# A causal and a masked attention block: the maxima run seven slots ahead instead of eight, and are transposed a slot later

## The chip, the cores and the metric

One Trainium2 chip, one of its cores. The metric is the time of the program on the device in microseconds (us), the median of three runs. TensorE is PE in the profile, VectorE is DVE, ScalarE is ACT, GpSimd is POOL, and SyncE is SP; an engine's name with a small q behind it means its queue, which issues transfers.

## The reference, cut to what matters

```python
def _L0_attn_ref(x, Wq, bq, Wk, bk, Wv, bv, Wo, bo):      # 8 sequences of 512 tokens, 16 heads of 8
    q = x @ Wq.T + bq; k = x @ Wk.T + bk; v = x @ Wv.T + bv
    scores = jnp.einsum('bhqd,bhkd->bhqk', q, k) / jnp.sqrt(jnp.float32(HEAD_DIM))
    scores = jnp.where(tril mask, scores, NEG)
    attn = jax.nn.softmax(scores, axis=-1)
    return (heads joined: attn @ v) @ Wo.T + bo

def _L0_ffn_ref(x, g_info, W_qkv, W_proj, b_proj):        # again 16 heads of 8, not causal
    sim = mean over heads of cos(q, g), scaled to 0..1 over all tokens
    pos = sim > 0.9                                      # two classes of tokens
    x_pos, x_neg = attention over the keys of one class, and of the other (5 first keys are in both)
    return (each token's own class; the 5 first tokens get the mean of both) @ W_proj + b_proj

x = x + _layernorm(_L0_attn_ref(_layernorm(x), ...))
x = x + _layernorm(_L0_ffn_ref(_layernorm(x), ...))
```

(The long lines are told in words here.) Everything is float32.

## The kernel before, in words

The kernel has two phases, one for each attention; `phase(tag, causal)` writes both. In each, a batch of 512 tokens has four *quads* of four heads. A *turn* handles two batches, so 8 quads (`STEPS`), numbered m = 0 to 7; there are four turns (`TURNS`): `first`, two in a loop (`middle`), and `last`, with `ahead` in front and `after` behind.

A quad needs two passes over its scores. The first pass makes scores with the queries on the partitions (kind `"S"`, lines 672 to 693, into the `work` banks of PSUM), and VectorE takes the maximum of each row (L953, tile `nm`). GpSimd splits the maxima into three bfloat16 parts (L1127 to L1137, tile `nms`, signal `split`), TensorE transposes them (kind `"mT"`, L699), ScalarE copies the result to SBUF (L867), and a small transfer puts the three rows into `qpad`, beside the queries, where they act as extra rows of the contraction. In phase 1 ScalarE issues this transfer (`send_max`, L837), in phase 2 SyncE does (L1271). The second pass makes the scores with the keys on the partitions and the maxima subtracted (kind `"ST"`, L710 and L716, into a ring of three `st` banks); its first tile of a quad waits for that transfer (`max_row`, L703 to L705). ScalarE takes the exponential (L853, tile `E`), GpSimd zeroes what lies above the diagonal in phase 1 (L1112, signal `tri_done`), and TensorE multiplies by the values (kind `"PV"`, L735 and L744).

The second pass of a quad has four *slots*, one for each block of 128 keys (kb = 0 to 3). In phase 1 the first slot has four exponentials of 512 columns, the second four of 384, the third two, the fourth one, because of the causal triangle. The first pass of a quad has 11 *uses* of a bank in phase 1 (`score_uses`: uses 0 to 3 are 512 keys for one head, 4 to 7 are 384, 8 and 9 are 256 for two heads, 10 is 128 for four) and 8 in phase 2. Each use of phase 1 also adds the mask of 128 columns per head (L691). The uses come in four groups (`MAXIMA_AT`: uses 0 to 2, 3 to 5, 6 and 7, 8 to 10 in phase 1; two each in phase 2), one group to a slot, two quads ahead of the exponentials.

The order of all work is written out by `turn_steps`, slot by slot, and by `ahead_steps` for what comes before the first slot. Every engine walks through the same list and picks its part, in order. Beside the attention itself a slot holds pieces of the work on neighbouring batches: the norms (`y_stats`, `xn`), `xT`, `q`, `k`, `tok`, the six `split` pieces of q and k with their stores to `q_scr` and `k_scr`, `oT` and `y`, and `OT`, which ends a quad. In phase 1 a slot's maxima and its other work are interleaved by share (lines 224 to 229); in phase 2 `spread` does that by a small table of costs. The step `"load"` stands in the slots 0 and 16 of a turn: SyncE then reads the next batch's rows into `qpad` and `kk` (L599, L603 in phase 1; L612 in phase 2).

On ScalarE in phase 1 the transfer of the maxima is not issued right behind the copy. The code keeps it as `late` and issues it behind the next exponential:

```python
                                if late:
                                    send_max(part, late)
                                    late = None
```

All lists wait on semaphores, and within an engine nothing overtakes: a step that waits holds all steps behind it.

Of the kernel before, what the change touches and what calls it, by code (L numbers as in the profile page):

```python
# [23 lines left out]
B, S, D, H, HD = 8, 512, 128, 16, 8  # L24
REG = 5
NB = S // 128
# [15 lines left out]
STEPS = 2 * QUADS  # L42
# [23 lines left out]
def score_uses(causal):  # L66

    if not causal:
        return [(i, [e, 2 + e], S) for i in range(NB) for e in range(2)]
    return ([(3, [g], 512) for g in range(4)] + [(2, [g], 384) for g in range(4)]  # L70
            + [(1, [0, 1], 256), (1, [2, 3], 256), (0, [0, 1, 2, 3], 128)])


def exp_uses(causal, kb):

    if not causal:
        return [([h], S) for h in (0, 2, 1, 3)]
    queries = S - 128 * kb
    together = min(4, 512 // queries)
    return [(range(h, h + together), queries) for h in range(0, 4, together)]  # L80
# [20 lines left out]
def posted(first):  # L101
# [38 lines left out]
MAXIMA_AT = {False: [range(2 * kb, 2 * kb + 2) for kb in range(NB)],  # L140
             True: [range(0, 3), range(3, 6), range(6, 8), range(8, 11)]}
# [10 lines left out]
def work_of(pieces, batch, two, slot=None):  # L152
    return [Step(k, batch=batch, two=two) for k, at in pieces if slot is None or at == slot]
# [16 lines left out]
def spread(maxima, others, causal):  # L170

    steps, left, spent = [], list(maxima), 0.0
    total = sum(pe_work(o, causal) for o in others)
    for o in others:
        work = pe_work(o, causal)
        while left and (len(maxima) - len(left)) * total <= (spent + work / 2) * len(maxima):
            steps.append(left.pop(0))
        steps.append(o)
        spent += work
    return steps + left  # L180


LAG = {True: 1, False: 2}


def turn_steps(causal, first, last):

    steps = []

    load_at = {2 if causal and first else 0: 1, 16: 2}  # L190
    for m in range(STEPS):
        for kb in range(NB):
            slot = 4 * m + kb
            lag = LAG[causal]
            load, lay = ([Step(kind, batch=load_at[at])] if at in load_at and not (last and load_at[at] == 2) else []
                         for kind, at in (("load", slot), ("lay", slot + 1 - lag)))
            steps += load

            others = [Step("ST", m, kb, use=n) for n in range(len(exp_uses(causal, kb)))]
            lag = LAG[causal]  # L200
            if slot >= lag or not first:
                values = [Step("PV", (slot - lag) // 4, (slot - lag) % 4, use=n) for n in range(1 if causal else 2)]
                if causal:
                    others += values
                else:
                    others = others[0:2] + values[0:1] + others[2:4] + values[1:2]
            maxima = [] if last and m + 2 >= STEPS else [Step("S", m + 2, use=n) for n in MAXIMA_AT[causal][kb]]
            others += lay
            if kb == 1 and not (last and m + 1 == STEPS):
                others.append(Step("mT", m + 1))  # L210
            if kb == 2 and (m > 0 or not first):
                others.append(Step("OT", m - 1))
            if causal and not first:
                others += work_of(PREP2_EVEN, -2, True, slot + SLOTS)
            if causal and not last:
                others += work_of(PREP1_EVEN, 2, False, slot)
            if not first:
                others += work_of(POST_ODD, -1, True, slot) + (work_of(PREP2_ODD, -1, True, slot) if causal else [])
            if causal and not last:
                others += work_of(PREP1_ODD, 3, False, slot)  # L220
            if not causal:
                others += work_of(NEG_EVEN, 0, True, slot) + work_of(NEG_ODD, 1, True, slot)
            others += work_of(POST_EVEN, 0, True, slot) + (work_of(PREP2_EVEN, 0, True, slot) if causal else [])
            if causal:
                slots = [o for o in others if o.kind in ("ST", "PV")]
                placed = [(n / len(maxima), 0, n) for n in range(len(maxima))] + [((n + 0.5) / len(slots), 1, n)
                                                                                 for n in range(len(slots))]
                steps += [(maxima, slots)[which][n] for _, which, n in sorted(placed)]
                steps += [o for o in others if o.kind not in ("ST", "PV")]
            else:  # L230
                steps += spread(maxima, others, causal)
    return steps


def ahead_steps(causal):

    steps = []
    if causal:
        steps = [Step(k) for k, _ in PREP1_EVEN if k not in SPLITS] + [Step(k) for k in SPLITS]
    steps += [Step("load", batch=0), Step("lay", batch=0)]  # L240
    steps += work_of([(k, at) for k, at in PREP1_ODD if at < 22], 1, False) if causal else []
    between = work_of([(k, at) for k, at in PREP1_ODD if at >= 22], 1, False) if causal else []
    n_uses = len(score_uses(causal))
    for n in range(2 * n_uses):
        steps.append(Step("S", n // n_uses, use=n % n_uses))
        steps += between[n // 2:n // 2 + 1] if n % 2 == 0 else []
        if n == n_uses + 3:
            steps.append(Step("mT", 0))
    return steps


def after_steps(causal):

    steps = [Step("PV", -1, kb, use=n) for kb in range(NB - LAG[causal], NB) for n in range(1 if causal else 2)]
    steps.append(Step("OT", -1))
# [123 lines left out]
def build(nc, x, near, rows, tri, far, reg_tables, out):  # L379
    with ExitStack() as ctx:  # L380
# [236 lines left out]
        def phase(tag, causal):  # L617
# [3 lines left out]

            zero = dict.fromkeys(SIGNALS, 0)
            ahead = Part(ahead_steps(causal), causal, zero, dict.fromkeys(RINGS, 0))
            first = Part(turn_steps(causal, True, False), causal, ahead.after(), ahead.rings, [ahead])
            middle = Part(turn_steps(causal, False, False), causal, first.after(), first.rings, [first])
            middle.tails.append(middle)

            middle_end = {k: middle.start[k] + (TURNS - 2) * middle.total[k] for k in SIGNALS}
            last = Part(turn_steps(causal, False, True), causal, middle_end, first.rings, [middle])
            after = Part(after_steps(causal), causal, last.after(), last.rings, [last])  # L630

# [13 lines left out]
            with nc.Block() as block:  # L645
# [185 lines left out]
                def _(act):  # L831
# [8 lines left out]
                    def part_work(part):  # L840
                        up, thru = part.upto, part.through
                        late = None
                        for step in part.steps:
# [3 lines left out]
                            if kind == "ST":  # L847
                                heads, queries = exp_uses(causal, kb)[step.use]
                                if step.use == 0:
                                    act.wait_ge(g["pv_done"], up("pv_done", step) - 3 + LAG[causal])  # L850
                                act.wait_ge(g["st_ready"], thru("st_ready", step))
# [475 lines left out]
```

## Time and profile before

| what | us |
|---|---|
| median of three runs | 972.36 |
| the three runs | 972.36, 970.45, 976.28 |
| the profiled execution | 980.54 |
| its span, first to last instruction | 978.8 |
| busy in it: TensorE | 788.2 (81%) |
| VectorE | 723.2 (74%) |
| ScalarE | 596.9 (61%) |
| GpSimd | 323.0 (33%) |

The profile was taken on one further execution, so its own time stands apart from the median. Phase 1 runs to about 503 us of the span, phase 2 from 545 us on; between them lie the classes of the tokens. The mean granted clock of TensorE was 0.924 of full speed; it was at half speed mostly before 60 us, between the phases, and at the end.

### The profile page before, as it was taken

The page shows a single profiled execution, that of the slowest core. Times are in us where ns is not written, and L with a number is a line of the kernel's source. Part 1 is how long each engine was busy: PE and PEld are TensorE (multiplying, and loading weights), DVE is VectorE, ACT ScalarE, POOL GpSimd, SP SyncE. Part 2 cuts the span into 40 slices and gives each one's busy share as a digit, 9 for nine tenths or more (in the row PEclk, how much of TensorE's full clock was granted, in tenths as well). Part 3 has the DMA queues.
Part 4 walks back from the last instruction along what each step waited for, and adds up shares of the span by engine and source line. Part 5 has one row for each costly group of instructions (what it writes and reads, how often), then busy time and mean ns, then how long its engine had stood idle before and what let it go on. Part 6 is the DMA issues. An engine that isn't in the chain of part 4 may idle for free. (4 is left out here: it accounts for less than half of the span.)

```text
span 978.8 us, 22404 instructions
## 1 busy us (share of the span) xinstructions
PE 788.2 (81%) x6789; PEld 357.6 (37%) x6789; DVE 723.2 (74%) x1374; ACT 596.9 (61%) x1161; POOL 323.0 (33%) x623
## 2 busy tenths in 40 slices
PE   2088998888888888889743289999998799999994
PEld 1044554444444444445322023333333233333332
DVE  3175777796868878596636589898979599899952
ACT  1135776566666666657532067777777578777882
POOL 3234544455444545545342010131313031313120
PEclk9579999999999999999886569999999799999997
DMA  4422512425233242502043030303030203030000
GB/s 128 116 75 72 129 27 60 115 67 125 61 79 85 58 123 67 124 9 58 10 94 97 15 72 3 73 13 73 14 73 13 73 12 74 13 73 13 3 13 11
DMA packets 52014, 59.14 MB, mean 60 GB/s; under 512 B 9062, under 2 KB 43830, under 8 KB 51894
## 3 DMA queue, kind: packets, MB, share of 16 engines
q1 hardware_dynamic: 51420, 57.31, 23.7%
q8 instruction: 62, 1.02, 0.5%
q14 instruction: 52, 0.43, 0.2%
q10 hardware_dynamic: 480, 0.39, 0.1%
HBM read 29.48 MB, written 27.30 MB: 58 GB/s over the span
## 5 line engine op out<-in xcount | busy, mean ns | idle before, releaser
L953 DVE TENSOR_REDUCE nm<-work 128x2 f32<-128x1024 f32 (+4 forms) x608 | 504.7, 878 | 109.3 <-PE work L691 62.7
L853 ACT ACTIVATE E<-st 128x512 f32<-128x512 f32 (+1 forms) x864 | 445.4, 585 | 166.1 <-PE st L710 87.7
L735 PE MATMUL pv<-E,vpad 128*32 128x256 f32 x2048 | 166.2, 398 | 2.3 <-ACT E L853 0.6
L689 PE MATMUL work<-kk,qpad 98*128 98x256 bf16 (+3 forms) x512 | 139.2, 311 | 29.8 <-DMA kk<-k_scr 15.4
L682 PE MATMUL work<-kk,qpad 50*128 50x512 bf16 x512 | 118.0, 410 | 34.3 <-DVE nm L953 19.6
L716 PE MATMUL st<-qpad,kk 101*128 101x256 bf16 (+3 forms) x512 | 120.3, 308 | 24.9 <-DMA qpad<-mT 14.8
L1112 POOL TENSOR_SCALAR_AFFINE_SELECT E<-E 128x512 f32<-128x512 f32 x128 | 81.8, 639 | 157.0 <-ACT E L853 156.6
L710 PE MATMUL st<-qpad,kk 53*128 53x512 bf16 x512 | 126.3, 393 | 6.1 <-DMA qpad<-mT 4.1
L744 PE MATMUL pv<-E,vpad 128*32 128x512 f32 (+3 forms) x1024 | 98.2, 456 | 11.3 <-POOL E L1112 8.8
L691 PE MATMUL work<-tri_sb,id 128*128 128x128 bf16 x512 | 99.4, 224 | 0.0
L1127 POOL CAST nms<-nm 128x16 bf16<-128x16 f32 x64 | 13.0, 204 | 210.2 <-DVE nm L953 210.2
L1100 POOL TENSOR_TENSOR rstd<-rstd,mhalf 128x4 f32<-128x4 f32 x32 | 32.5, 1016 | 147.0 <-DVE rstd L933 144.0
L689 PEld LDWEIGHTS work<-kk,qpad 98*128 98x128 bf16 x512 | 50.9, 100 | 72.9 <-DVE nm L953 27.9
L735 PEld LDWEIGHTS pv<-E,vpad 128*32 128x32 f32 x2048 | 41.0, 109 | 85.4 <-issue 51.9
L710 PEld LDWEIGHTS st<-qpad,kk 53*128 53x128 bf16 x512 | 41.9, 94 | 69.2 <-issue 18.8
L716 PEld LDWEIGHTS st<-qpad,kk 101*128 101x128 bf16 x512 | 41.7, 99 | 62.4 <-ACT E L853 22.3
L682 PEld LDWEIGHTS work<-kk,qpad 50*128 50x128 bf16 x512 | 25.2, 94 | 99.0 <-DVE nm L953 50.0
L691 PEld LDWEIGHTS work<-tri_sb,id 128*128 128x128 bf16 x512 | 51.6, 101 | 19.9 <-issue 11.0
L777 PE MATMUL work<-near_sb,xn 128*128 128x128 f32 x64 | 11.8, 313 | 46.5 <-DVE xn L1039 39.1
L862 ACT COPY oT<-pv 128x512 f32<-128x512 f32 x64 | 39.0, 610 | 4.0 <-PE pv L735 2.1
L1176 POOL TENSOR_TENSOR parts<-res,parts 128x512 bf16<-128x512 f32 x32 | 36.9, 1155 | 5.2 <-ACT parts L899 5.2
L867 ACT COPY mT<-st 12x512 bf16<-12x512 bf16 x32 | 18.2, 569 | 31.1 <-PE st L699 31.1
(134 smaller groups left out, 862.3 us busy)
## 6 DMA issues: line engine op xcount, KB each, us to landing
q_scr<-parts SPq DMA_DIRECT2D x192, 64.0 KB, 2.0
k_scr<-parts SPq DMA_DIRECT2D x192, 64.0 KB, 2.0
qpad<-q_scr SPq DMA_DIRECT2D x64, 192.0 KB, 4.2
kk<-k_scr SPq DMA_DIRECT2D x16, 384.0 KB, 6.6
kk<-k_scr SPq DMA_DIRECT2D x32, 192.0 KB, 5.1
x_all<-x SPq DMA_DIRECT2D x8, 256.0 KB, 5.7
out<-x_all SPq DMA_DIRECT2D x8, 256.0 KB, 2.4
qpad<-mT SPq DMA_DIRECT2D x64, 6.0 KB
```

Source lines behind the costliest of these rows:

```text
L682: mm = nc.tensor.matmul(bank[:, k, :], qrow[r:r + MAX_ROW2, par, p, i * 128:(i + 1) * 128], krow[r:r + MAX_ROW2, par, p, :], start=True, s ...
L689: mm = nc.tensor.matmul(o, qpad[0:MAX_ROW, par, c, h, i * 128:(i + 1) * 128], kk[0:MAX_ROW, par, p * S:p * S + keys], start=True, stop=False)
L691: mm = nc.tensor.matmul(o[:, keys - 128:keys], id16[:], tri_sb[:], start=False, stop=True)
L710: nc.tensor.matmul(bank, krow[r:r + ROWS2, par, p, kb * 128:(kb + 1) * 128], qrow[r:r + ROWS2, par, p, :], start=True, stop=True).then_inc ...
L716: mm = nc.tensor.matmul(bank[:, a * queries:(a + 1) * queries], kk[0:ROWS, par, p * S + kb * 128:p * S + (kb + 1) * 128], qpad[0:ROWS, par ...
L735: mm = nc.tensor.matmul(pv[32 * h:32 * h + VW, cut], vpad[:, par, kb, 4 * c + h, :], E[:, kb, h, cut], start=(kb == 0 and step.use == 0), ...
L744: mm = nc.tensor.matmul(pv[32 * h:32 * h + VW, lo:S], vpad[:, par, kb, 4 * c + h, :], E[:, kb, h, 0:S - lo], start=(kb == 0), stop=(kb == ...
L853: nc.scalar.activation(E[:, kb, heads[0]:heads[-1] + 1, 0:queries], src, ACT.Exp, scale=SCALE).then_inc(g["exp_done"], 1)
L862: nc.scalar.copy(oT[:, m % 2, :], pv[:]).then_inc(g["pv_read"], 1)
L953: nc.vector.tensor_reduce(dst, src, AX.X, ALU.max, negate=True).then_inc(g["max_done"], 1)
L1112: nc.gpsimd.affine_select(out=diag, in_=diag, compare_op=ALU.is_ge, fill=0.0, base=0, pattern=[[0, 4], [1, 128]], channel_multiplier=-1).t ...
L1176: nc.gpsimd.tensor_tensor(parts[:, k, 2, :], res[:, k, :], parts[:, k, 0, :], ALU.subtract).then_inc(g[name], 1)
```

## The change

`LEAD = 7` replaces the fixed distance of eight slots. The group that is computed in a slot is the one that belongs to the slot seven further on, so the first slot of quad m holds the last group of quad m+1, and the other three hold the first three groups of quad m+2. The transposes of quad m+1 go from the end of the second slot into the third one, behind its first two score tiles, and in phase 1 they are now among the steps that are interleaved with the maxima. `ahead_steps` makes seven groups instead of eight, and sets the first transposes after the 15th use in phase 1, as before, and after the 10th instead of the 12th in phase 2.

```diff
+LEAD = 7
...
-            maxima = [] if last and m + 2 >= STEPS else [Step("S", m + 2, use=n) for n in MAXIMA_AT[causal][kb]]
+            ahead, group = divmod(slot + LEAD, NB)
+            maxima = [] if last and ahead >= STEPS else [Step("S", ahead, use=n) for n in MAXIMA_AT[causal][group]]
             others += lay
-            if kb == 1 and not (last and m + 1 == STEPS):
-                others.append(Step("mT", m + 1))
+            if kb == 2 and not (last and m + 1 == STEPS):
+                others.insert(2, Step("mT", m + 1))
...
-                slots = [o for o in others if o.kind in ("ST", "PV")]
+                slots = [o for o in others if o.kind in ("ST", "PV", "mT")]
...
-                steps += [o for o in others if o.kind not in ("ST", "PV")]
+                steps += [o for o in others if o.kind not in ("ST", "PV", "mT")]
...
-    for n in range(2 * n_uses):
-        steps.append(Step("S", n // n_uses, use=n % n_uses))
-        steps += between[n // 2:n // 2 + 1] if n % 2 == 0 else []
-        if n == n_uses + 3:
+    uses = [(g // NB, n) for g in range(LEAD) for n in MAXIMA_AT[causal][g % NB]]
+    for k, (m, n) in enumerate(uses):
+        steps.append(Step("S", m, use=n))
+        steps += between[k // 2:k // 2 + 1] if k % 2 == 0 else []
+        if k == n_uses + (3 if causal else 1):
             steps.append(Step("mT", 0))
```

Four lines are added above them, so every line of the kernel from `phase` on has a number higher by four in the changed kernel.

**First place: ScalarE, phase 1, from the second slot's exponentials of a quad to the first slot of the next.** The exponentials of 128x384 are the second slot's, the two of 128x2x256 the third's, 128x4x128 the fourth's. Before:

```order
L853 ACTIVATE E<-st 128x384 x4
L867 COPY mT<-work 12x512
L853 ACTIVATE E<-st 128x2x256
L837 DMA qpad<-mT 3x4x512
L853 ACTIVATE E<-st 128x2x256
L853 ACTIVATE E<-st 128x4x128
L853 ACTIVATE E<-st 128x512 x4
```

And in the changed kernel:

```order
L857 ACTIVATE E<-st 128x384 x4
L857 ACTIVATE E<-st 128x2x256 x2
L871 COPY mT<-work 12x512
L857 ACTIVATE E<-st 128x4x128
L841 DMA qpad<-mT 3x4x512
L857 ACTIVATE E<-st 128x512 x4
```

The copy moves behind both exponentials of the third slot, and the transfer moves from behind the first of them to behind the fourth slot's only one.

**Second place: TensorE, phase 1, from the fourth slot's score tile of a quad on.** `work<-kk,qpad` are uses of the first pass (L689), `work<-tri_sb,id` their mask, `st<-qpad,kk` score tiles of the second pass. Before, that tile, use 9 for its two heads and the first of the four heads of use 10:

```order
L716 MATMUL st<-qpad,kk 128x128 x4
L689 MATMUL work<-kk,qpad 128x256
L691 MATMUL work<-tri_sb,id 128x128
L689 MATMUL work<-kk,qpad 128x256
L691 MATMUL work<-tri_sb,id 128x128
L689 MATMUL work<-kk,qpad 128x128
L691 MATMUL work<-tri_sb,id 128x128
```

And in the changed kernel, from the fourth slot's tile to the next quad's first two:

```order
L720 MATMUL st<-qpad,kk 128x128 x4
L693 MATMUL work<-kk,qpad 128x384
L695 MATMUL work<-tri_sb,id 128x128
L748 MATMUL pv<-E,vpad 32x256 x4
L786 MATMUL work<-xT,near_sb 128x512
L693 MATMUL work<-kk,qpad 128x256
L695 MATMUL work<-tri_sb,id 128x128
L693 MATMUL work<-kk,qpad 128x256
L695 MATMUL work<-tri_sb,id 128x128
L720 MATMUL st<-qpad,kk 128x512 x2
```

Uses 9 and 10 (and 0, which stood ahead of the next quad's first tile) have left this stretch; use 7 and use 8 stand in it.

**Third place: TensorE, phase 2, around the transposes of the maxima (`st<-id,nms`), from a value matmul of the second slot on.** Before:

```order
L735 MATMUL pv<-E,vpad 32x256 x4
L699 MATMUL st<-id,nms 12x128 x4
L682 MATMUL work<-kk,qpad 128x512 x2
L710 MATMUL st<-qpad,kk 128x512 x2
L735 MATMUL pv<-E,vpad 32x256 x4
```

And in the changed kernel:

```order
L739 MATMUL pv<-E,vpad 32x256 x4
L686 MATMUL work<-kk,qpad 128x512 x2
L714 MATMUL st<-qpad,kk 128x512 x2
L703 MATMUL st<-id,nms 12x128 x4
L739 MATMUL pv<-E,vpad 32x256 x4
```

The transposes move behind a use of the first pass and two score tiles.

## Rows read from the trace of the kernel before

**Rows 1.** The table of stretches, phase 1 and one turn of phase 2: busy us
```profile
core 0: us, PE busy (x) PEld busy (x) DVE busy (x) ACT busy (x) POOL busy (x), PEclk, DMA share, GB/s
68.80:484.40 415.60, 361.44 (x3021) 193.61 (x3019) 313.63 (x756) 263.00 (x511) 202.78 (x366) 0.97 0.30 76
...
569.00:663.60 94.60, 90.54 (x848) 31.10 (x844) 86.10 (x106) 75.36 (x149) 15.96 (x51) 0.95 0.19 40
```
**Rows 2.** What TensorE waited for, 60 to 490 us: total us, times, longest
```profile
PE st L716 <- DMA qpad<-mT: 14.8, 6, 3.7
PE work L689 <- DVE nm L953: 10.1, 15, 1.5
PE st L716 <- ACT E L853: 10.0, 27, 0.6
PE pv L744 <- POOL E L1112: 7.9, 8, 3.0
PE work L777 <- DVE nm L953: 7.4, 7, 1.5
```
**Rows 3.** The same view, 568 to 948 us
```profile
PE work L682 <- DVE nm L953: 12.5, 15, 1.3
```
**Rows 4.** Timeline, a quad of phase 1: start, duration, instruction, [idle before <-releaser]
```profile
145.31 0.60 ACT L853 ACTIVATE E<-st 128x512 f32<-128x512 f32 x1
145.41 0.75 ACTq L837 DMA_DIRECT2D qpad<-mT  x1
...
147.21 0.39 PE L716 MATMUL st<-qpad,kk 101*128 101x128 bf16 x4
...
147.69 0.60 ACT L853 ACTIVATE E<-st 128x512 f32<-128x512 f32 x1 [0.89 <-PE st L716]
...
148.46 0.28 PE L689 MATMUL work<-kk,qpad 98*128 98x256 bf16 x1 [0.87 <-DVE nm L953]
...
150.07 0.39 PE L689 MATMUL work<-kk,qpad 98*128 98x512 bf16 x1
...
150.35 0.60 PE L716 MATMUL st<-qpad,kk 101*128 101x512 bf16 x2
```
**Rows 5.** DMA issues: KB each, median us from issue to landing
```profile
q_scr<-parts SPq DMA_DIRECT2D x192, 64.0 KB, 2.0
...
m_scr<-rowsT SPq DMA_DIRECT2D x1, 40.0 KB, 1.8
```
**Rows 6.** Timeline, the last quad of phase 1
```profile
481.29 0.74 ACTq L837 DMA_DIRECT2D qpad<-mT  x1
...
484.39 0.82 PE L716 MATMUL st<-qpad,kk 101*128 101x512 bf16 x3
```
**Rows 7.** Timeline, a quad of phase 1 in which q and k are made
```profile
160.81 0.39 PE L716 MATMUL st<-qpad,kk 101*128 101x128 bf16 x4
...
161.87 0.59 ACT L853 ACTIVATE E<-st 128x512 f32<-128x512 f32 x1
...
163.75 0.59 PE L716 MATMUL st<-qpad,kk 101*128 101x512 bf16 x2
```
**Rows 8.** Timeline, a quad of phase 1 with a load
```profile
173.10 0.77 ACTq L837 DMA_DIRECT2D qpad<-mT  x1
...
173.42 0.38 SPq L603 DMA_DIRECT2D kk<-k_scr  x1
...
180.77 0.60 PE L716 MATMUL st<-qpad,kk 101*128 101x512 bf16 x2 [3.66 <-DMA qpad<-mT]
```
**Rows 9.** Timeline, two quads of phase 2
```profile
585.94 1.43 SPq L1271 DMA_DIRECT2D qpad<-mT  x2
...
590.55 0.38 PE L710 MATMUL st<-qpad,kk 53*128 53x512 bf16 x2
...
713.19 0.20 POOL L1137 CAST nms<-nmr 128x16 bf16<-128x16 f32 x1 [0.17 <-POOL nmr L1134]
...
715.24 0.39 PE L699 MATMUL st<-id,nms 128*12 128x128 bf16 x4
```
**Rows 10.** Timeline, the start of phase 2
```profile
562.47 0.21 POOL L1129 TENSOR_TENSOR nmr<-nm,nms 128x16 f32<-128x16 f32 x1 [7.08 <-issue]
```

More of the change, by code:

```diff
@@ L243, in ahead_steps @@
     n_uses = len(score_uses(causal))
-    for n in range(2 * n_uses):
-        steps.append(Step("S", n // n_uses, use=n % n_uses))
-        steps += between[n // 2:n // 2 + 1] if n % 2 == 0 else []
-        if n == n_uses + 3:
+    uses = [(g // NB, n) for g in range(LEAD) for n in MAXIMA_AT[causal][g % NB]]
[3 more added lines that the diff above has]
+        if k == n_uses + (3 if causal else 1):
             steps.append(Step("mT", 0))
+    assert len(between) <= (len(uses) + 1) // 2
     return steps
```

## The prediction

> **Reading.** I read the table of stretches first [rows 1]. In phase 1 (68.8 to 484.4 us) TensorE is busy for 361 of 416 us, VectorE for 314, ScalarE for 263; in one turn of phase 2 TensorE has 90.5 of 94.6 and VectorE 86.1. So TensorE's program order sets the pace in both phases, with VectorE close behind in phase 2. Next I read what TensorE waits for. In phase 1 five waits matter [rows 2]: 14.8 us for the transfer of the maxima into `qpad` (6 times), 10.1 for a reduction that holds a `work` bank, 10.0 for an exponential (27 times: the fourth score tile of a quad needs the bank of the first), 7.9 for GpSimd's diagonal mask, 7.4 for a bank ahead of the normed rows' transposes. In phase 2 the largest is 12.5 [rows 3].
>
> Then I followed one quad of phase 1 in the order of time [rows 4]. ScalarE issues the maxima's transfer at 145.41, in the third slot. TensorE starts the fourth slot's score tile at 147.21, ScalarE its exponential at 147.69, and the next quad's first score tile, which needs the transfer, starts at 150.35. The transfer has 4.9 us. This is the cover that the change touches.
>
> **What moves.** The number of instructions hardly changes; three things move.
>
> *1. The transfer is issued a slot later (phase 1).* ScalarE holds it back until it has started the exponential after the copy of `mT`. That was the first of the third slot's two; it is now the fourth slot's only one (the first place of the order shows it). It follows the start of that exponential by 0.1 (145.31, 145.41). How long a 12 KB transfer takes from issue to landing is in no row. The nearest are 64 KB stores at 2.0 us and a 40 KB one at 1.8 [rows 5]; the transfer is smaller, so 1.8 is my lower end, and the upper one is 3.1, the time from an issue at 481.29 to a tile at 484.39 that didn't wait for it [rows 6]. I take 2.0. From the fourth slot's tile to the next quad's first one the chain then is 0.48 (to the exponential) + 0.1 + 2.0 + 0.07 (to TensorE) = 2.65 us. Where `q` and `k` are made in that quad, ScalarE's bias and cast stand in front of the exponential: 160.81 to 161.87 is 1.06 [rows 7], and the chain is 3.2.
> Today these stretches are 3.14 with 0.87 of waiting, so 2.27 of work, in the one quad, and 2.94 in the other. The new order takes work out of them besides (see 2), so the chain decides everywhere. The change is -0.5 where a reduction made TensorE wait in the stretch, +0.4 where none did, +0.3 in `q`/`k` quads; a mean of +0.2 over the 25 quads without a load: **+5 us**.
>
> *2. Score uses leave the short stretch and enter the long one (phase 1).* Between the fourth slot's tile and the next quad's first one stood uses 9, 10 and the next 0; now 7 and 8 stand there. In columns, those of the mask included, 768 + 1,024 + 640 against 512 + 768, so 1,152 fewer. 640 columns take 0.28 us (150.07 to 150.35), hence 0.5 per quad. They now stand between the first and the fourth slot's tiles, where TensorE is the bound; in the short stretch the room stays empty, since TensorE works in order and stands before the score tile. 31 quads x 0.5 = **+15.5 us**.
> Against it: uses 8 to 10 make the first slot 600 columns, 0.26 us, longer ahead of its fourth score tile, where the wait is 10.0 / 27 = 0.37. 27 x 0.26 = **-7 us**. Of the 7.4 us of bank waits I take half away, because VectorE catches up while TensorE stands: **-4 us**.
>
> *3. The split of the maxima waits for use 10 in the first slot.* GpSimd's five small operations now wait for a reduction of that slot, and the first slot's diagonal mask is queued behind them; the value matmul of the second slot needs it. Today that wait is 7.9 us in 8 times, 1.0 each. Where `tok` lies between there is room; where only `oT` lies there (two quads of eight) there may now be too little. Four more waits of 1.0: **+4 us** (ends: 0, and 1.0 in all 31).
>
> *Quads with a load (6).* The transfer is issued at 173.10 among the loads of 1.2 MB, whose last issue is at 173.42, and TensorE waits 3.66 us for it, until 180.77 [rows 8]. So the drained backlog releases it. Issued 2 to 3 us later it has a few 64 KB stores more ahead of it: 0 to 1.5 us each; I take 0.3, near the lower end, because the loads are most of the backlog: **+2 us**.
> The Trainium skill's page "DMA: Bandwidth & Descriptors" (Queues, rings and completion order) says that every DMA engine takes turns between the queue rows it has work for, packet by packet. By that the transfer would be through in about its own 2 us, and these quads would cost what the others do, +0.2 instead of +0.3 each; the trace disagrees, with 7.6 us from issue to use. The same page's rules for kernel authors ask to issue a transfer early and to wait late, which speaks against this change; the sum by it is the one above.
>
> *Phase 2.* The transfer is SyncE's and follows the copy at once. In a quiet quad it is issued at 585.94 and the next quad's first tile starts at 590.55 without a wait [rows 9]; the pair of issues takes 1.43, so 1.2 us are spare with 2.0 for the landing. The copy moves behind two exponentials, about 1 us: covered, barely. Without the cover it would be 1 us in each of 31 quads. The split ends at 713.39 and the transposes start at 715.24, 1.85 later; the split now starts a slot later (94.6 / 32 = 3.0 us), the transposes 1 us later, so the slack is spent to within 0.1: **+1 us**.
>
> *Starts.* Each phase begins with one group fewer: phase 1 gains about **1 us**. In phase 2 GpSimd stands still for 7.08 us inside the first split, until 562.47 [rows 10], and four uses follow the transposes in either order: no gain there.
>
> **Sum:** 5 + 15.5 - 7 - 4 + 4 + 2 + 1 - 1 = +15.5 us. The profiled execution took 980.5 us (span 978.8 and 1.7 around it), 8.2 above the median of the three runs, 972.4. By its own time the changed kernel would take 996; against the median the difference gives **988 us**. About 0.5% (5 us) is what a measurement of this kernel can tell from no change.
>
> **Rivals.**
> *A, the balance wins (faster).* The first slot had the most exponentials and three long uses, the fourth one tile and three uses; the new order spreads them. If the transfer lands so soon that the short stretch stays bound by TensorE's own work, term 1 goes, the 0.5 us of term 2 merely changes place, and -7, -4 and +2 stay: 963 us. The point is a landing within about 1.1 us of the issue (1.8 of work is left in the stretch, 0.65 of it is gone before). For it: the waits it removes are there. Against it: no transfer in the rows lands in less than 1.8.
> *B, it evens out (same).* Terms 1 and 2 are met by the long stretch's own waits (7.9, 10.0, 7.4), because ScalarE, VectorE and GpSimd catch up while TensorE stands: 0 to +5 us, 972 to 977.
> *C, the split comes too late in phase 2 (slower still).* If it isn't done when TensorE reaches the transposes, all tiles behind them wait; 0.5 us in 30 quads makes 1003 us. It decides when the split falls more than 0.1 further behind. For it: VectorE is 91% busy there. Against it: where VectorE is late, TensorE's next use waits for it too, and the transposes with it.
>
> **Chances.** The forecast 0.52, A 0.12, B 0.16, C 0.20. The range for 8 in 10 takes in transfers of 1.8 to 3.1 us and a load term of 0 to 9, and reaches to B and C: 972 to 1004. Faster by over 0.5%: 0.12; within: 0.16; slower: 0.72.
>
> **What would show it.** Right: the score tiles' wait for `qpad<-mT` comes in nearly all quads of phase 1, 0.5 to 1.2 us each, over 30 us in all instead of 14.8; the fourth tile's wait for the exponential nearly goes; phase 2 is as long as before within 3 us. Wrong: phase 1 isn't longer (A, B), or phase 2 takes most of the loss (C), or the transfer is covered in quiet quads.

## The result and the profile after

The changed kernel took 1039.5 us (median of 4 runs, 1036.3 to 1044.9), the kernel before 974.3 (median of 4, 970.5 to 977.9): a ratio of 1.066, with a 95% interval of 1.061 to 1.070. The forecast was 988, in a range of 972 to 1004. The profiled execution took 1040.8 us, its span is 1039.0.

The page of the changed kernel, busy time of the engines and the granted clock in 40 slices:

```profile
PE 816.5 (79%) x6789; PEld 357.3 (34%) x6789; DVE 715.0 (69%) x1374; ACT 596.3 (57%) x1161; POOL 323.8 (31%) x623
...
PEclk9578999899999899999876579999898889898986
```

TensorE issues as many matmuls as before, yet is busy for 816.5 us instead of 788.2. VectorE and ScalarE are busy for a little less than before, GpSimd for 0.8 us more. So there is more in this result than waiting.

The table of stretches of the changed kernel, from the first score tile to the last one of phase 1 and of phase 2, then two neighbouring quads of phase 2:

```profile
core 0: us, PE busy (x) PEld busy (x) DVE busy (x) ACT busy (x) POOL busy (x), PEclk, DMA share, GB/s
69.10:523.20 454.10, 383.45 (x3080) 199.35 (x3081) 307.75 (x764) 263.47 (x523) 208.63 (x371) 0.95 0.27 69
599.00:1019.60 420.60, 378.70 (x3446) 130.30 (x3442) 334.99 (x445) 306.42 (x595) 75.27 (x204) 0.91 0.14 35
720.00:733.00 13.00, 9.88 (x102) 3.32 (x94) 12.31 (x15) 9.90 (x20) 5.55 (x10) 0.97 0.08 24
733.00:746.00 13.00, 12.87 (x89) 4.54 (x90) 6.65 (x8) 7.32 (x14) 1.03 (x5) 0.63 0.00 1
```

And the same stretches of the kernel before:

```profile
68.80:492.80 424.00, 368.22 (x3069) 196.38 (x3068) 316.25 (x765) 268.77 (x523) 206.29 (x371) 0.98 0.29 74
569.00:959.90 390.90, 363.74 (x3442) 132.29 (x3438) 331.88 (x443) 301.73 (x595) 77.47 (x204) 0.97 0.16 37
```

Each phase is 30 us longer, and in each about half of that is standing and half is TensorE's own work. Phase 1: 454.1 - 424.0 = 30.1, of which busy 383.5 - 368.2 = 15.2 and idle the other 14.9. Phase 2: 420.6 - 390.9 = 29.7, busy 15.0 and idle 14.7. The granted clock (PEclk, the column behind GpSimd's) is 0.95 instead of 0.98 and 0.91 instead of 0.97. The last two rows of the first table show where it goes: a quad in which TensorE is idle for 3.1 of 13 us, and behind it one that gets a clock of 0.63, so much of it at 1.2 GHz instead of 2.4.

What TensorE waited for, over the whole changed kernel:

```profile
engine line waited for: us in total, times, longest us
PE st L720 <- DMA qpad<-mT: 43.3, 31, 5.5
...
PE st L714 <- DMA qpad<-mT: 16.4, 8, 3.5
...
PE work L757 <- DVE nm L957: 9.3, 8, 1.8
...
PE pv L748 <- issue: 7.2, 8, 1.8
...
PE pv L748 <- POOL E L1116: 4.7, 6, 1.2
...
PE st L720 <- ACT E L857: 3.2, 8, 0.8
```

L720 is the score tile of phase 1, L714 that of phase 2. In phase 1 the wait for the transfer has gone from 6 times to 31 and from 14.8 us to 43.3 [rows 2]; the wait of the fourth tile for the exponential from 10.0 to 3.2. In phase 2, where the prediction had the transfer covered, TensorE now waits for it 16.4 us in 8 times. Before it was 4.1 in 4:

```profile
PE st L710 <- DMA qpad<-mT: 4.1, 4, 1.6
```

Two timelines show the two kinds. A quad of phase 1, which answers to the one of [rows 4]:

```profile
150.35 0.75 ACTq L841 DMA_DIRECT2D qpad<-mT  x1
...
152.46 0.61 PE L720 MATMUL st<-qpad,kk 101*128 101x512 bf16 x2 [0.47 <-DMA qpad<-mT]
```

From issue to tile 2.11 us, and TensorE stands at the end of it. In the quads without `q` and `k` work it stands for 1.0 to 1.2 there. A quad of phase 2:

```profile
724.13 0.20 POOL L1141 CAST nms<-nmr 128x16 bf16<-128x16 f32 x1 [0.17 <-POOL nmr L1138]
...
725.66 0.56 ACT L871 COPY mT<-st 12x512 bf16<-12x512 bf16 x1
...
728.09 1.27 POOL L1167 TENSOR_TENSOR x_all<-x_all,y_sb 128x512 f32 x1 [0.21 <-POOL y_sb L1163]
...
729.67 0.44 SPq L1281 DMA_DIRECT2D out<-x_all  x1
730.32 1.50 SPq L1275 DMA_DIRECT2D qpad<-mT  x2
...
733.05 0.74 PE L714 MATMUL st<-qpad,kk 53*128 53x512 bf16 x2 [2.49 <-DMA qpad<-mT]
```

The copy is done at 726.22, but the transfer is issued at 730.32, 4.1 us later. Ahead of it on SyncE's queue stands a store of the output (`x_new1`, in the second slot of the quads 2 and 6 of a turn, in the first turn only in quad 6: seven in the phase), and that store waits for GpSimd's addition, done at 729.36. In the order before, the transfer stood at the end of the second slot and was ahead of the store. Moving it into the third slot put it behind, and the second slot's store became a gate for the next quad's exponentials.

### The profile page after: what moved, and what is told of

Read it like the earlier page. It is cut to its first block and busy times, and to the rows that moved or that the text cites. A ratio compares the mean times of both kernels' runs of the same rounds, so it can differ in the third digit from the quotient of the medians.

```text
span 1039.0 us, 22402 instructions
## 1 busy us (share of the span) xinstructions
PE 816.5 (79%) x6789; PEld 357.3 (34%) x6789; DVE 715.0 (69%) x1374; ACT 596.3 (57%) x1161; POOL 323.8 (31%) x623
## 5 line engine op out<-in xcount | busy, mean ns | idle before, releaser
L957 DVE TENSOR_REDUCE nm<-work 128x2 f32<-128x1024 f32 (+4 forms) x608 | 509.9, 880 | 161.0 <-PE work L695 96.9
L739 PE MATMUL pv<-E,vpad 128*32 128x256 f32 x2048 | 177.0, 419 | 1.8 <-ACT E L857 0.6
L720 PE MATMUL st<-qpad,kk 101*128 101x256 bf16 (+3 forms) x512 | 125.2, 318 | 46.6 <-DMA qpad<-mT 43.3
L693 PE MATMUL work<-kk,qpad 98*128 98x256 bf16 (+3 forms) x512 | 145.4, 317 | 19.0 <-DMA kk<-k_scr 15.7
L714 PE MATMUL st<-qpad,kk 53*128 53x512 bf16 x512 | 129.6, 412 | 21.2 <-DMA qpad<-mT 16.4
L686 PE MATMUL work<-kk,qpad 50*128 50x512 bf16 x512 | 120.7, 419 | 27.9 <-DVE nm L957 18.3
L1116 POOL TENSOR_SCALAR_AFFINE_SELECT E<-E 128x512 f32<-128x512 f32 x128 | 84.2, 658 | 92.1 <-ACT E L857 91.8
L695 PE MATMUL work<-tri_sb,id 128*128 128x128 bf16 x512 | 105.4, 230 | 0.0
L739 PEld LDWEIGHTS pv<-E,vpad 128*32 128x32 f32 x2048 | 42.8, 111 | 83.4 <-issue 54.5
L720 PEld LDWEIGHTS st<-qpad,kk 101*128 101x128 bf16 x512 | 41.8, 101 | 81.0 <-DMA qpad<-mT 43.0
L714 PEld LDWEIGHTS st<-qpad,kk 53*128 53x128 bf16 x512 | 40.1, 95 | 79.4 <-ACT E L857 31.0
L695 PEld LDWEIGHTS work<-tri_sb,id 128*128 128x128 bf16 x512 | 53.2, 104 | 25.2 <-issue 14.7
L781 PE MATMUL work<-near_sb,xn 128*128 128x128 f32 x64 | 12.3, 323 | 39.5 <-DVE xn L1043 39.5
L748 PEld LDWEIGHTS pv<-E,vpad 128*32 128x32 f32 x1024 | 21.2, 110 | 47.3 <-issue 36.2
```

Of the source, the lines that this page charges most:

```text
L686: mm = nc.tensor.matmul(bank[:, k, :], qrow[r:r + MAX_ROW2, par, p, i * 128:(i + 1) * 128], krow[r:r + MAX_ROW2, par, p, :], start=True, s ...
L693: mm = nc.tensor.matmul(o, qpad[0:MAX_ROW, par, c, h, i * 128:(i + 1) * 128], kk[0:MAX_ROW, par, p * S:p * S + keys], start=True, stop=False)
L695: mm = nc.tensor.matmul(o[:, keys - 128:keys], id16[:], tri_sb[:], start=False, stop=True)
L714: nc.tensor.matmul(bank, krow[r:r + ROWS2, par, p, kb * 128:(kb + 1) * 128], qrow[r:r + ROWS2, par, p, :], start=True, stop=True).then_inc ...
L720: mm = nc.tensor.matmul(bank[:, a * queries:(a + 1) * queries], kk[0:ROWS, par, p * S + kb * 128:p * S + (kb + 1) * 128], qpad[0:ROWS, par ...
L739: mm = nc.tensor.matmul(pv[32 * h:32 * h + VW, cut], vpad[:, par, kb, 4 * c + h, :], E[:, kb, h, cut], start=(kb == 0 and step.use == 0), ...
```

## The experiments

The theory after reading this: (1) in phase 1 the transfer's own 2 us decide every quad; (2) in phase 2 the loss is the store's place on SyncE's queue; (3) each of these waits costs about as much again by the clock. The rivals: the loss comes from seven slots as such (maxima later, VectorE and GpSimd behind), and the busier TensorE is contention or chance.

### Which phase

```diff
-LEAD = 7
+LEAD = {True: 7, False: 8}      # e1: by causal, so phase 1 changed, phase 2 as before
+LEAD = {True: 8, False: 7}      # e2: the other way round
```

The transposes' place goes with it, by phase. 

> The change in phase 1 alone; phase 2 keeps the lead of eight slots and the old place of the transposes. Theory T (two separate late transfers, one in each phase, each about half of the loss): 1004 us, 30 above before, first to last score tile of phase 1 454 us against 424, phase 2's 391 as before. Rival L (phase 2 carries the loss, phase 1 only 15 as predicted): 989 us. Rival U (the chip's clock ran lower in that series for its own reasons): within 5 us of before.

> The change in phase 2 alone. Theory T: 1004 us, phase 2 some 420 us against 391, eight waits for qpad<-mT of 2 to 3.5 us, where SyncE's store of the output stands before the transfer; phase 1 as before. Rival L: 1025 us. Rival U: within 5 us of before.

Measured: e1 1008.0 us, 1.034 of before (1.026 to 1.041); e2 1005.6 us, 1.032 (1.024 to 1.040). The product is 1.067, the full change 1.066: two losses of about equal size, each in its own phase. The changed phase has the same length in each as in the full change (454.3 and 420.7 us).

### The two halves of the edit

e3 has seven slots with the transposes at the end of the second slot, as before; e4 has eight slots with the transposes in the third.

```diff
-            if kb == 2 and not (last and m + 1 == STEPS):
-                others.insert(2, Step("mT", m + 1))
+            if kb == 1 and not (last and m + 1 == STEPS):     # e3
+                others.append(Step("mT", m + 1))
...
-LEAD = 7
+LEAD = 8                                                      # e4, with the new place
```

> Lead of seven slots in both phases, but the transposes stay at the end of the second slot. Both late transfers are gone (ScalarE sends behind the third slot's first exponential, SyncE sends ahead of the output's store), the uses stand where the change puts them. Theory T (the transfers carry all of it): 970 to 985 us, waits for qpad<-mT as before (15 and 4 us). Rival S (with the transposes early, the split of the maxima, which the change makes a slot later, isn't ready): TensorE waits for GpSimd's nms, 0.5 us or more in most quads, 990 to 1010 us.

> Lead of eight slots as before, but the transposes in the third slot: only the transfers are late, the uses stand where they stood. Theory T: both losses stay, 1020 to 1040 us. In phase 1 the stretch from the fourth slot's tile to the next quad's first one holds 0.5 us more of uses than in the changed kernel, so its waits for qpad<-mT are smaller by up to 0.5 us in a quad (some 28 us instead of 43). Rival M (moving the uses is half of the loss): 1005 us or less.

Measured: e3 983.3 us, 1.006 (1.002 to 1.010); e4 996.9 us, 1.018 (1.010 to 1.025). Together they would make 1.024, and the change makes 1.066, so most of the loss is in their meeting. The theory had e4 at 1020 to 1040 and missed; the time is the one of rival M. In phase 1, e4 has 26.3 us of waiting for the transfer in 17 quads and the full change 43.3 in 31: with eight slots the short stretch still holds the longer uses and covers part of the transfer. In its profile (1002.5 us, the slowest of its four runs) phase 1 takes 439.2 us, 15 more than before, and phase 2 396.5, 6 more. In phase 2, e4 waits 8.2 us in 8 times, mostly 0.6, where the full change waits 16.4, mostly 2.0 to 2.5. The timeline of e4 shows why:

```profile
704.29 0.20 POOL L1143 CAST nms<-nmr 128x16 bf16<-128x16 f32 x1 [0.17 <-POOL nmr L1140]
...
708.08 0.56 ACT L873 COPY mT<-st 12x512 bf16<-12x512 bf16 x1
708.66 1.27 POOL L1169 TENSOR_TENSOR x_all<-x_all,y_sb 128x512 f32 x1 [0.21 <-POOL y_sb L1165]
...
710.25 0.44 SPq L1283 DMA_DIRECT2D out<-x_all  x1
710.89 1.50 SPq L1277 DMA_DIRECT2D qpad<-mT  x2
713.63 0.50 PE L716 MATMUL st<-qpad,kk 53*128 53x512 bf16 x2 [0.61 <-DMA qpad<-mT]
```

GpSimd splits the maxima, then works on `y_sb` and `x_all`, and the store waits for that. With eight slots the split is done 3.6 us ahead of the copy (704.49 to 708.08), with seven 1.3 (724.33 to 725.66); the work behind it on GpSimd shifts alike, so the addition ends 1.3 us after the copy's end in e4 and 3.1 after it in the change. Seven slots alone also have a price that the full change hides: in e3 the value matmuls of phase 1 wait 16.4 us for GpSimd's mask, instead of 7.9 [rows 2], and phase 1 takes 434.1 us in its profile against 419.8 to 426.0 in three profiles of the old order, although it waits no longer for the transfer than before (15.1 us in 6 times).

### Sending at once, and the store behind

In e5 ScalarE issues the transfer of phase 1 right behind the copy; in e6 SyncE takes the output store of phase 2 behind the maxima's transfer. e7 does both.

```diff
-                                late = step if causal else None                     # e5
+                                if causal:
+                                    send_max(part, step)
...
+                        order, held_back = [], None                                 # e6, on SyncE
+                        for step in part.steps:
+                            if step.kind == "x_new1" and not causal and part is not after:
+                                held_back = step
+                                continue
+                            order.append(step)
+                            if step.kind == "mT" and held_back:
+                                order.append(held_back)
+                                held_back = None
-                        for step in part.steps:
+                        for step in order:
```

> The changed kernel, but in phase 1 ScalarE issues the maxima's transfer right behind the copy of mT, not behind the next exponential. Theory T (in phase 1 the late issue is the cause): the waits for qpad<-mT fall from 43 us to those of the quads with a load, under 20, and the time falls by 20 to 30 us to about 1013. Rival B (the uses that changed their slot cost the time, whatever the transfer does): 1034 to 1040 us, though the waits are gone. The send makes ScalarE wait for its own copy, which may cost some 0.1 us in each quad, 3 us in all.

> The changed kernel, but in phase 2 SyncE issues the store of the output behind the maxima's transfer of that quad instead of ahead of it. Theory T (the transfer is held up by the store, which waits for GpSimd's last addition): the eight waits of 2 to 3.5 us vanish, 16.5 us of waiting, and with the granted clock back the time falls by 20 to 30 us to about 1013. Rival B (the uses and transposes that changed places cost the time): under 8 us are gained.

> The changed kernel with both places mended: in phase 1 ScalarE issues the maxima's transfer right behind their copy (this alone took the changed kernel to 1.045 of before), and in phase 2 the output store goes on SyncE's queue behind the transfer (alone 1.026). If the two losses are separate, the savings add up: 1.0655 - 0.021 - 0.039 = 1.005 of before, with phase 1 at about 442 us and phase 2 at about 386 us. If they share a cause that either mend removes, the time stays at 1.02 or above. If seven slots were good for both phases once no transfer is late, it would be below 0.99.

Measured: e5 1019.3 us, 1.045 (1.037 to 1.053); e6 1001.2 us, 1.026 (1.018 to 1.034); e7 986.7 us, 1.006 (1.004 to 1.009). The savings add up. In e5 the transfer is waited for 24.0 us in 7 times: once for 1.2 at the first tile of the phase, and 22.7 us in the six quads with a load, 8 more than in the kernel before. But phase 1 is far from mended by it. In e7 it is this:

```profile
65.30:507.50 442.20, 378.79 (x3081) 198.91 (x3082) 306.95 (x764) 261.83 (x523) 208.96 (x371) 0.95 0.28 71
```

That is 12 us less than in the change and still 18 more than before: 7.6 more of standing (63.4 against 55.8) and 10.6 more of TensorE's own work. So of phase 1's 30 us the late sending carries 11 to 20 (11.2 in e5's profile; the medians fall by 20.2 from the change to e5 and by 14.6 from e6 to e7). The rest belongs to the seven slots and the later transposes: seven slots alone made 3 to 10 us in e3 (by the medians and by the profiles). How it divides further was not tried. In phase 2 the mend is whole. e6 has the order of TensorE's instructions unchanged, and still its phase 2 is this:

```profile
601.00:986.50 385.50, 355.65 (x3446) 128.30 (x3442) 332.50 (x445) 304.41 (x595) 75.41 (x204) 0.97 0.17 38
...
PE st L716 <- DMA qpad<-mT: 3.9, 5, 1.4
```

35.1 us shorter than in the change, where the wait removed is 16.4 - 3.9 = 12.5. The other part is TensorE's busy time, 378.7 to 355.7 at the same matmuls, with a clock of 0.97 instead of 0.91. It saved 38 us by the medians, where 20 to 30 were expected. So the store was the cause in phase 2, and most of its price is TensorE's slower work. It is also 5.4 us shorter than phase 2 of the kernel before, and in e7, e9 and e11 that phase takes 380.2 to 381.7 us: the change as such is a small gain there.

### The parts worth keeping

e9 leaves phase 1 as before and has e6's phase 2. e11 is e9 with the transfer of phase 1 sent at once.

> Phase 1 as before the change, phase 2 as in the changed kernel with the output's store behind the maxima's transfer. Theory T, from the run with the store behind alone, whose phase 2 took 385.6 us against 391: 967 to 972 us, 3 to 5 faster than before. Rival N (that difference was the clock of one execution): 972 to 977 us.

> Phase 1 as in the kernel before (eight slots, transposes at the end of the second slot) but with ScalarE issuing the maxima's transfer right behind the copy; phase 2 changed, with the output store behind the maxima's transfer. Phase 2 should be 381 to 386 us again, against 391 in the kernel before. In phase 1 the transfer was hidden outside of the load quads (11.0 us in 6 waits); if those waits shrink with the earlier issue, 2 to 5 us go and the time is 0.990 to 0.995 of before; if the transfer is as late in the load quads because of SyncE's loads, phase 1 stays at 424 to 426 us and the time is 0.995; if the 0.7 us that ScalarE spends on the issue ahead of an exponential costs more than that, it is 0.998 to 1.005.

Measured: e9 973.4 us against 980.0 for the kernel before beside it, 0.995 (0.992 to 0.999). e11 963.1 us against 979.2, **0.982** (0.979 to 0.985). That beats both kernels. The rows of e11, its two phases and its wait for the transfer:

```profile
69.40:488.20 418.80, 370.71 (x3069) 197.40 (x3068) 315.99 (x765) 265.56 (x523) 206.98 (x371) 0.97 0.30 75
564.00:944.20 380.20, 353.49 (x3448) 127.95 (x3444) 332.46 (x445) 304.41 (x595) 75.66 (x204) 0.98 0.16 38
...
PE st L722 <- DMA qpad<-mT: 5.7, 5, 2.3
```

In phase 1 the wait falls from 14.8 us to 5.7, more than any branch of the expectation had. Behind the next exponential's start is later than it sounds, since ScalarE's other work and the wait for a score tile come in between: in the kernel before the issue follows the copy's end by 0.1 to 2.6 us (median of the 32 quads 0.9), in e11 by 0.1. Part of the difference between e9 and e11 may be chance: phase 1 of e9 and of e2 have one and the same order, and took 426.0 and 419.8 us in their profiles, with 376.3 and 367.5 busy. The intervals of the two ratios, from all their runs, don't overlap.

### The clock by itself

Is the lower clock a cause of the longer time or a mark of it? These kernels give TensorE matmuls whose results are overwritten, at the place where it would wait for the transfer, and leave the transfer as late as it is.

```diff
+                                    if causal:                          # e10 and e12
+                                        for _ in range(16):
+                                    if not causal and m in (3, 7):      # e13
+                                        for _ in range(32):
+                                            nc.tensor.matmul(bank[:, 0:128], id16[:], tri_sb[:], start=True, stop=True)
                                     name = "max_row%d" % (m % 2)
                                     pe.wait_ge(g[name], up(name, step))
```

e10 is the changed kernel with 16 of them in every quad of phase 1, e12 the kernel before with the same, e13 the changed kernel with 32 in eight quads of phase 2, seven of which have their transfer behind the store.

> The changed kernel, with 16 matmuls of 128 columns put ahead of the first score tile of each quad of phase 1, into the bank that the tile is about to overwrite: about 0.85 us of useless work where TensorE now stands for 1.0 us. Theory C (the idle gaps make the granted clock fall, and half of the loss is matmuls at the lower clock): half clock in phase 1 falls from some 50 us towards 27, TensorE's other work there takes 8 to 15 us less, and the time falls by 5 to 12 us although work was added. Rival D (the gaps cost only themselves, the clock has other reasons): the work is added where a gap is shorter than it, in the quads with q and k, +0.4 us in 12 quads: 1040 to 1045 us.

> The order of the kernel before with 16 matmuls of 128 columns ahead of each quad's first score tile in phase 1 (their results are overwritten): the control for the same edit in the changed kernel, where 29 us of added work left the time 4 us lower. Here 26 of 32 quads have no wait at that place. If the filling pays only because it covers gaps in which the clock is lost, this kernel gets slower by nearly the whole added work less what falls into other gaps: 1.015 to 1.03 of before. If added work in phase 1 costs little whatever the order (other engines set its pace), it is 1.000 to 1.005. If it gets faster than before, the filling itself raises the clock, and the changed kernel's result says little about its gaps.

> The changed kernel with 32 matmuls of 128 columns, some 1.7 us, ahead of the first score tile of quads 3 and 7 of each turn in phase 2, the quads whose transfer is held up by the output store and where TensorE waits 2.0 to 3.5 us; the results are overwritten, and the transfer is as late as before. If a gap costs only its own length, nothing is gained: 1.065 of the kernel before, or a little more. If the gap also costs clock in the work behind it, which in phase 2 is the 14.9 us by which TensorE's own busy time grew, a part of that comes back although no wait ends earlier: phase 2 goes from 420.6 us to 406 to 416 us, its time at half clock from 79 us to under 60, and the ratio is 1.050 to 1.060.

Measured: e10 1035.7 us, 1.059 (1.054 to 1.065); e12 984.6 us, 1.004 (0.999 to 1.008); e13 1021.9 us, 1.041 (1.035 to 1.047). e13 settles phase 2. One of its filled places, and its phase 2:

```profile
732.16 0.44 SPq L1286 DMA_DIRECT2D out<-x_all  x1
732.80 1.50 SPq L1280 DMA_DIRECT2D qpad<-mT  x2
...
732.98 1.96 PE L714 MATMUL st<-tri_sb,id 128*128 128x128 bf16 x32
...
735.46 0.47 PE L719 MATMUL st<-qpad,kk 53*128 53x512 bf16 x2 [0.52 <-DMA qpad<-mT]
```

```profile
735.40:748.40 13.00, 12.87 (x130) 4.95 (x131) 10.37 (x14) 9.82 (x20) 1.04 (x5) 1.00 0.03 9
601.30:1002.40 401.10, 373.26 (x3704) 142.59 (x3700) 333.38 (x445) 305.06 (x595) 75.41 (x204) 0.97 0.16 37
...
L714 PE MATMUL st<-tri_sb,id 128*128 128x128 bf16 x256 | 15.7, 219 | 0.0
```

The store and the transfer are as late as ever, and the tile still starts 2.7 us after the transfer's issue. Only the standing has become work, 15.7 us of it. Behind the filled place the clock is 1.00, where the changed kernel had 0.63. The phase is 19.5 us shorter (401.1 against 420.6), and TensorE's own work is 373.3 - 15.7 = 357.6 us, within 2 us of what it is in e6. The transfers are the same as in the change, so contention with them doesn't make TensorE's work longer. The gap lowers the clock, and the clock makes the 20 us. It gave back more than expected (4 to 15).

In phase 1 the same is likely but not shown as well. e10 carries 512 extra matmuls, some 31 us by the row above, and its ratio is 1.059 against 1.066, while its clock there is 0.97 instead of 0.95; the two intervals overlap, and it gave back 4 us by the medians where 5 to 12 were expected. Taking the added matmuls off their busy time says little, as the rows of neighbouring matmuls overlap: in the control e12, with the clock at 0.98 as before, it would make TensorE's own work 10 us less than before. The control's time is 5 us above before by medians, not the 15 to 30 that was expected if filling paid only in gaps: added work costs little in phase 1 in either order. Nor does the amount of standing set the clock there: e4 stands for 56.1 us in phase 1, the kernel before for 55.8, and e4 is busy for 383.1 us at a clock of 0.93. A part of phase 1's busy time is chance besides: the order before had 368, 368 and 376 us in three profiles, the changed one 382 to 385 in four.

## Why the prediction was wrong

The direction was right and the first step's mechanism held. Two steps were missing: a queue in phase 2, and the clock.

- **Term 1, the transfer decides in phase 1.** Right as a mechanism. Its landing was taken as 2.0 us; the quad above has 2.11 from issue to tile. The wait came 31 times and made 43.3 us; the 10.1 us of waiting for a reduction in the same stretch went, as this term had it.
- **Term 2, less work in the short stretch.** Right as to standing. The fourth tile's wait fell by 6.8 us (7 forecast; uses 8 to 10 are 640 columns longer than 0 to 2, not 600, which changes it by half a us). The wait of 7.4 us for a bank ahead of the normed rows' transposes (L777, now L781) is gone, but a new one for the same reductions stands ahead of the transposes that end a quad (`OT`, L757), 9.3 us in 8 times. So instead of -4 the two make about +2.
- **Term 3, the mask.** About right, though the table of waits hides it. The wait under GpSimd's name fell from 7.9 to 3.9 us in phase 1, but that of the value matmuls under `issue` rose from 2.2 to 7.2, and those end where a mask ends too, at 453.37 here:

```profile
452.73 0.64 POOL L1116 TENSOR_SCALAR_AFFINE_SELECT E<-E 128x512 f32<-128x512 f32 x1
...
453.47 1.06 PE L748 MATMUL pv<-E,vpad 128*32 128x512 f32 x8 [1.37 <-issue]
```

  With 2.4 us for an exponential, new in the change, the value matmuls wait 13.5 us instead of 10.1: +3.4, where +4 was forecast. In e3, where TensorE hardly stands at the transfer, they wait 26.4.
- **Quads with a load.** Under-sized: the waits of the six are now 1.9 to 5.5 us, 21.7 together, where they made 14.8; +2 was forecast.
- **Sum of phase 1.** The terms make +14.5, and TensorE's idle time grew by 14.9; the agreement is luck. Outside the quads with a load the transfer is waited for 21.6 us, less the 10.1 of reductions that went: +11.5, where term 1 and the moved uses of term 2 had +20.5. The bank waits are 6 above their term and the quads with a load 5 above theirs, and that makes up for it. But the phase grew by 30. The sum took TensorE's own work as fixed. It grew by 15, and no term and no rival had that. e7 shows that this isn't the late sending alone.
- **Phase 2, "The transfer is SyncE's and follows the copy at once".** This step failed. It was read from a quiet quad [rows 9], and the change moves the transfer past a store that shares the queue and waits for GpSimd. In the other quads the cover held but for one wait of 0.5. +1 was forecast; 29.7 came, of which the wait is 12.3 (16.4 against 4.1) and most of the rest the clock, and e6 takes it all away. The prediction's own test, phase 2 within 3 us, is what caught it.
- **Starts.** The first score tile of phase 1 comes at 69.05 us, 0.2 later instead of 1 sooner: small either way.
- **Rival A** asked for a landing within 1.1 us: excluded, as quiet quads have 2.1 from issue to tile. **Rival B**, that standing lets the others catch up, fell: the standing was dearer than its length. **Rival C** named phase 2 and the split. The split's lateness was indeed needed for the loss (e4 against the change), but through GpSimd's work behind it and the store, not through the transposes, whose wait for it in phase 2 is 0.7 us. By the prediction's own figures the slack was 1.85 + 1 - 3.0, so 0.1 short and not 0.1 to spare; in the quad shown, the split ends at 724.33, just ahead of the transposes.

The rule that the prediction quoted from the Trainium skill's page "DMA: Bandwidth & Descriptors" (Rules for kernel authors), to issue a transfer early and to wait late, held in both phases: in phase 1, e11 issues 0.8 us sooner behind the copy than the kernel before (by the medians) and saves 9 us of waiting, and in phase 2, e6 gives the transfer its place ahead of the store back and saves 12.5.

## What to carry to other kernels

When a step is moved, walk each queue it issues on, and write down what it now stands behind and what that waits for; a store whose time doesn't matter by itself becomes critical when something urgent is put behind it. Count a wait on TensorE that recurs at more than its length: here 12.5 us of it in phase 2 came with 23 us of slower matmuls (the change against e6), so it is worth filling or, better, removing. And test the halves of a scheduling edit apart, by phase: here one phase had a gain in it that the sum of the two hid.

## What the runs showed of the hardware

- **A gap lowers the clock of the work behind it, and filler work can be cheaper than a gap.** Value matmuls of one shape in phase 2 averaged 398 ns in the kernel before and 419 in the change:

```profile
L735 PE MATMUL pv<-E,vpad 128*32 128x256 f32 x2048 | 166.2, 398 | 2.3 <-ACT E L853 0.6 <-ACT oT L862 0.5
```

```profile
L739 PE MATMUL pv<-E,vpad 128*32 128x256 f32 x2048 | 177.0, 419 | 1.8 <-ACT E L857 0.6
```

  At all seven places of phase 2 where the transfer stands behind a store, the clock falls within about a microsecond of the gap's end and stays at half for 3 to 10 us, although TensorE works without a pause. Behind the tile at 733.05:

```profile
733.00:742.00 9.00, 8.95 (x53) 2.55 (x54) 4.22 (x5) 4.80 (x9) 1.03 (x5) 0.50 0.01 2
743.00:754.00 11.00, 10.92 (x111) 3.56 (x110) 10.28 (x13) 8.99 (x18) 1.04 (x6) 1.00 0.32 78
```

  In e13, 15.7 us of work without use took 19.5 us off the phase. The Trainium skill's page "TensorE: Matmul & The Clock Gate" (What's actually happening) says that the clock is granted by how busy the array has lately been; the two quads at 720 and 733 us, with 0.97 and 0.63, agree.
- **A small transfer on ScalarE's queue moves late among SyncE's loads.** In e11 it is issued at 174.83, among the loads, and the tile that waits for it starts 5.7 us later, where the quiet quad of the change shown above has 2.1:

```profile
174.83 0.77 ACTq L843 DMA_DIRECT2D qpad<-mT  x1
175.09 0.82 SPq L605 DMA_DIRECT2D qpad<-q_scr  x2
...
180.49 0.60 PE L722 MATMUL st<-qpad,kk 101*128 101x512 bf16 x2 [0.87 <-DMA qpad<-mT]
```

  From 175 to 178 none of its packets moves, while SyncE's queue (q1) takes all the time of the 16 DMA engines; 13 of its 15 packets (q10) move between 178 and 179. The packets, megabytes and share of the engines in these two stretches:

```profile
q1 hardware_dynamic: 328, 0.75, 100.2%
...
q1 hardware_dynamic: 110, 0.23, 102.5%
q10 hardware_dynamic: 13, 0.01, 4.0%
```

  What holds it back, no run tells.

- **The same order took 420 and 426 us in two profiles of phase 1**, with TensorE's busy time 9 us apart and the phase's order unchanged, so a difference of a few us in one profile of this kernel is no finding.
